# Attention with rotated keys and a two-expert router on 8 cores: turned maxima as whole-array products, projections side by side, router logits with the values, and keys' waves added by GpSimd from a table

## The chip, the cores and the metric

The kernel runs on the 8 cores of one Trainium2 chip, in one launch and with no traffic between cores. The metric is the device time in microseconds of the slowest core. Five engines work in a core, each through its own list of instructions in order: TensorE (PE in the rows, its weight loads PEld), VectorE (DVE), ScalarE (ACT), GpSimd (POOL), and SyncE (SP), which here only issues DMAs. They wait for one another on semaphores.

## The reference

```python
xn = layernorm(x)                                    # x: 1 x 2048 x 128
q, k, v = split(xn @ w_qkv.T)                        # 16 heads of 64
fenc = fourier @ w_fproj.T + b_fproj                 # 2048 x 64, the same for every head
q = q * cos + rotate_half(q) * sin + fenc
k = k * cos + rotate_half(k) * sin + fenc
attn = softmax(q @ k.T * 64 ** -0.5)
a = (attn @ v) @ w_out.T + b_out
gates = softmax(xn @ w_router.T)                     # 8 experts, the two best kept
# each expert takes at most 320 tokens, counted in order of position; gates renormalised
y = sum_e combine[:, e] * (silu(xn @ w_gate.T) @ w_down[e].T)
return x + a + y
```

All of it is float32. `fenc`, the "waves", depends on the position alone and not on the head or its weights.

## The kernel before

Each core owns 256 of the 2048 queries and computes keys and values for all tokens itself. The 16 heads are 8 **pairs** (one head in partitions 0 to 63, the other in 64 to 127). The attention of a pair takes 8 **turns** of two blocks of 128 keys, so there are 64 turns, numbered 0 to 63 through the whole program; turn t belongs to pair t // 8. A turn is one event `S` (16 score products, then the `Exp` on ScalarE into `probs`), and on even turns two events `O` (16 matmul records together, values times probabilities). GpSimd adds up `probs` (`add_up`, L285, L301) for the denominators: seven adds and a `fold` (L307) a pair; in the last pair VectorE does it.

The order is written out in `make_plan` (L98): it gives each event a turn, and each engine walks through the same list and does its own part of each event. While pair p is attended to, the keys of pair p + 1 are made, in four **chunks** c of 512 tokens:

- `kk`: TensorE projects the keys of a chunk into one of two banks (`k_bank`), VectorE multiplies by the sines into `k_sin` (L823) and by the cosines in place (L824), SyncE issues four DMAs that move `k_sin` into `k_turn` with even and odd rows swapped (L362).
- `kf`: TensorE adds the waves into the bank (`waves`, a 98-row product, L575), VectorE adds `k_turn` (L831), ScalarE casts to `kh` (L666). `kl` (L832): VectorE takes the rest into `kl`. Scores are three products of high and low parts; a bank is free for the next chunk but one only after `kl`.
- `mx` (L495): TensorE multiplies 128 own queries with a chunk of `kh` into a bank of the **ring** (three banks, filled and emptied in order; each fill waits until the fill three places ahead of it was read, and the first `mx` of two also makes room for the second), VectorE reduces it to row maxima (L848). After the 16 of a pair, `mneg` (L853) holds the negated maxima. `mq` (L502): TensorE turns them into rows by four half-array products with the identity (8 matmul records), ScalarE casts them to `mq` (L684). The first `S` of a pair waits for that cast.
- `qp`, `qs`, `ql`: the queries of the next pair; TensorE projects, VectorE rotates (L842, L843), GpSimd adds twice (L932, L934), ScalarE casts `qh` (L679), GpSimd takes the rest (L938). `wh`, `wl`: its weights in two parts (L628, L921).
- `v`: values of a group of two pairs, two blocks of 128 tokens a ring fill (L689). `den` and `pj`: denominators and the output projection of the pair before, `pj` as two ring fills, one for each head (L541), which VectorE adds to `acc` (L892).
- `lg` (L508): router logits, 48 products of 8 columns in turns 51 to 55; `lt`, `rank`, `ct`, `hd`, `ex`: the experts, in turns 56 to 61.

`START` is the written-out order ahead of turn 0.

```python
for ev in EVENTS: ...        # each engine: its own part of every event, in this order
rows[t] = sorted(rows[t], key=lambda ev: ev[0] != "mx")     # last turn of a pair: maxima ahead of S
plan[t] = rows.get(t, []) + cols.get(t, []) + full.get(t, [])
```

Of the kernel before, what the change touches and what calls it, by code (L numbers as in the profile page):

```python
# [45 lines left out]
ROWS = (TOP, BOT)  # L46
QSETS = 3
# [16 lines left out]

def mx_events(p, c, i):
    return [("mx", p, c, i, h) for h in range(2)]
# [20 lines left out]
QUERY_AT = -11  # L87
WEIGHTS_AT, NEXT_WEIGHTS_AT = -13, -10
MAX_AT = ((-8, 0, 0), (-7, 0, 1), (-6, 1, 0), (-5, 1, 1), (-4, 2, 0), (-3, 2, 1), (-2, 3, 0), (-1, 3, 1))
# [4 lines left out]
EXPERT_AT = {("gh",): 44, ("gl",): 44, ("lg", 0): 51, ("lg", 1): 53, ("lg", 2): 55, ("lg", 3): 55, ("lt",): 56, ("rank", 0): 56, ("rank", 1): 56,  # L94
# [3 lines left out]
def make_plan():  # L98
# [15 lines left out]
    for p in range(PAIRS):  # L114
        b = TURNS * p
        last = p == PAIRS - 1
        at(cols, b + TURNS, "oc", p)
        at(cols, b + TURNS - last, "fold", p)
        at(cols, b + (TURNS if last else DEN_AT), "den", p)
# [4 lines left out]
        for s, c, i in FIRST_MAX_AT if p == 1 else MAX_AT:  # L124
            for ev in mx_events(p, c, i):
                at(rows, b + s, *ev)
        for h in range(2):
            at(rows, b + (TURNS + 2 if last else PROJ_AT), "pj", p, h)
    for p in range(1, PAIRS):
        b = TURNS * p  # L130
        for kind in ("qp", "qs", "ql"):
            at(full, max(b + QUERY_AT, 0), kind, p)
# [4 lines left out]
    for p in range(1, PAIRS):  # L137
        at(full, TURNS * p + MAX_TURNED_AT, "mq", p)
    for g in range(PAIRS // GROUP):
        for s in range(BLOCKS // V_BLOCKS):  # L140
            at(full, GROUP * TURNS * (g - 1) + 1 + 2 * s if g else FIRST_VALUES_AT[s], "v", g, s)
# [3 lines left out]
    cols[ALL].sort(key=lambda ev: (ev[0] != "O" or ev[1] == ALL - 1, ev[0] != "den", ev[0] != "O"))  # L145
# [30 lines left out]
def block_kernel(nc, x_in, w_in, wv_in, wf_in, wo_in, bo_in, wr_in, wg_in, wd_in, cos_in, sin_in, swapped_in, four_in,  # L176
                 ident_in, tri_in, earlier_in, out):
    with ExitStack() as ctx:
# [25 lines left out]
        wvh, wvl = sb("wvh", [P, PAIRS * P], F32R), sb("wvl", [P, PAIRS * P], F32R)  # L204
# [3 lines left out]
        q_turn, q_sum, fenc = (sb(n, [P, OWN]) for n in ("q_turn", "q_sum", "fenc"))  # L208
# [3 lines left out]
        mparts, mneg = sb("mparts", [P, 2 * OWN_BLOCKS, CHUNKS]), sb("mneg", [P, 2 * OWN_BLOCKS])  # L212
        inverse = sb("inverse", [P, OWN_BLOCKS, 2])
# [27 lines left out]
        ident_here, gate_here, router_here, route_here = sem("ident_here"), sem("gate_here"), sem("router_here"), sem("route_here")  # L241
# [70 lines left out]
        def _(sp):  # L312
# [33 lines left out]
            load(w_raw[:, :], w_in[1], w_here)  # L346
            load(wg[:, :], wg_in, gate_here)
            load(wr[:, :], wr_in, router_here)
            load(swapped[:, :], swapped_in, swapped_here)
            for ev in EVENTS:  # L350
# [30 lines left out]
        def _(pe):  # L381
# [40 lines left out]
            def values(t):  # L422
# [3 lines left out]
                if p % GROUP == 0:  # L426
                    wait_read(pe, ("v", g, n))
# [9 lines left out]
            def waves(to, at):  # L437
                return mm(to, wf[0:FROWS, :], four[0:FROWS, at], start=False, stop=False)

            def fill(ev):  # L440
# [20 lines left out]
                elif kind == "fe":  # L461
                    pe.wait_ge(wf_done, 1)
                    pe.wait_ge(four_done, 1)
                    last = mm(to[:, 0:OWN], wf[0:FROWS, :], four[0:FROWS, 0:OWN])
# [19 lines left out]
                elif kind == "v":  # L484
# [5 lines left out]
                    w = slice(GROUP * P * g, GROUP * P * (g + 1))  # L490
                    for j in range(V_BLOCKS):
                        b = V_BLOCKS * s + j
                        at = slice(P * b, P * (b + 1))
                        last = three(to[:, GROUP * P * j:GROUP * P * (j + 1)], xh[:, at], xl[:, at], wvh[:, w], wvl[:, w])
# [7 lines left out]
                elif kind == "mq":  # L502
                    pe.wait_ge(mneg_ready, ev[1] + 1)
                    for i_q in range(OWN_BLOCKS):
                        for h in range(2):
                            n = OWN_BLOCKS * h + i_q
                            last = mm(to[ROWS[h], P * i_q:P * (i_q + 1)], mneg[:, n:n + 1].to_broadcast([P, DH]), ident[:, :])
                elif kind == "lg":  # L508
                    for j in range(PER):
                        at = slice(P * (PER * ev[1] + j), P * (PER * ev[1] + j + 1))  # L510
                        last = three(to[:, EXPERTS * j:EXPERTS * (j + 1)], xh[:, at], xl[:, at], wr_high[:, :], wr_low[:, :])
# [14 lines left out]
                elif kind == "den":  # L526
                    p = ev[1]
                    pe.wait_ge(folded, p + 1)
                    final = p == PAIRS - 1
                    for i_q in range(OWN_BLOCKS):  # L530
                        for h in range(2):
                            last = halves(to[:, 2 * i_q + h:2 * i_q + h + 1], sums[:, p % 2, h, 0, P * i_q:P * (i_q + 1)], ones[:, 0:1],
                                          start=(i_q == 0 and h == 0), stop=not final)
                    if final:
                        pe.wait_ge(exp_done, ALL)
# [5 lines left out]
                elif kind == "pj":  # L541
                    _, p, h = ev
                    if p == 0:
                        pe.wait_ge(wo_here, 16)
                    pe.wait_ge(o_copied, p + 1)
                    for i in range(OWN_BLOCKS):
                        last = mm(to[:, D * i:D * (i + 1)], o_raw[ROWS[h], P * i:P * (i + 1)], wo[ROWS[h], p, :])
                last.then_inc(filled, 1)

            for ev in EVENTS:  # L550
# [5 lines left out]
                elif kind == "O":  # L556
                    values(ev[1])
                elif kind in READER:
# [16 lines left out]
                elif kind == "kf":  # L575
# [16 lines left out]
        def _(act):  # L592
# [11 lines left out]
            def handle(ev):  # L604
# [411 lines left out]
```

## Time and profile before

| what | value |
|---|---|
| median of 3 runs | 314.21 us (313.1 to 314.69) |
| profiled execution, its own time | 314.43 us |
| its span on the slowest core (core 1) | 312.6 us |
| spans of the cores | 307.5 to 312.6 us |
| TensorE matmul busy | 281.4 us, 90% |
| VectorE busy | 205.6 us, 66% |
| GpSimd busy | 157.9 us, 50% |
| ScalarE busy | 129.7 us, 41% |

Busy times overlap between engines, and a matmul's end is modelled with the length of its pipeline in it, so that the distance between starts, and not a duration, says what a matmul costs in a stream. The chain that ended last gives TensorE 71% of the span, VectorE 9%, ScalarE 6%, DMAs 4% and GpSimd 3%.

### The profile page before, as it was taken

Reading aid. Unit: us, or ns where it says so; the run is one execution under the profiler, and the core shown is the slowest. Engines: PE = TensorE matmul, PEld = TensorE weight load, DVE = VectorE, ACT = ScalarE, POOL = GpSimd, SP = SyncE. Lnnn points to the kernel's source line nnn. Section 1 sums busy time; section 2 is a strip of 40 time slices with the busy share of each in tenths; the row PEclk is TensorE's granted clock in tenths of the full one; section 3 lists DMA queues with packets and bytes.
Section 4 is the critical chain, followed back from the end, with each engine's and each line's share of the span. In section 5 each row is a group of like instructions: output and inputs, shape, how many; then the busy total and the mean of one; then the engine's idle time right before and its main releaser. Section 6 shows DMA issues by size and latency. Waiting matters only on the chain.

```text
span 312.6 us, 6403 instructions; the slowest of 8 cores (307.5 to 312.6 us)
## 1 busy us (share of the span) xinstructions
PE 281.4 (90%) x2494; PEld 209.2 (67%) x2494; DVE 205.6 (66%) x421; ACT 129.7 (41%) x202; POOL 157.9 (50%) x101
## 2 busy tenths in 40 slices
PE   7577987799898999999999999999999999997994
PEld 7454555567676767776777677767676777864653
DVE  1854655667667886788678677766876676067582
ACT  1457342325353444354534553364435334231211
POOL 0242202356747685778568856885697657400000
PEclk9978999699999999999999999999999999697899
DMA  6992002501224121112111311131111110000000
GB/s 119 300 283 107 0 1 61 142 17 36 59 60 156 34 63 35 36 34 61 34 36 36 77 32 30 43 77 31 30 45 34 35 29 8 2 0 2 0 2 18
DMA packets 10573, 17.21 MB, mean 55 GB/s; under 512 B 2630, under 2 KB 4264, under 8 KB 10288
## 3 DMA queue, kind: packets, MB, share of 16 engines
q1 hardware_dynamic: 10544, 16.81, 20.5%
q8 instruction: 20, 0.33, 0.5%
q14 instruction: 9, 0.07, 0.1%
HBM read 9.33 MB, written 0.13 MB: 30 GB/s over the span
## 4 chain that ended last, share of the span: by engine, by line
PE 71%; DVE 9%; ACT 6%; DMA 4%; POOL 3%; issue 3%; SPq 1%; DVEq 0%; ACTq 0%
PE ring L383 22%; PE scores_at L383 21%; PE oT L383 17%; PE k_bank L383 11%; DMA probs<-in_x 3%; DVE mparts L848 3%; POOL sums L301 2%; ACT probs L601 2%; DVE acc L892 1%; ACT v L689 1%; ACT probs L639 1%; DMA k_turn<-k_sin 1%; SPq L314 1%; DVE cos L751 1%; DVE k_bank L831 1%
## 5 line engine op out<-in xcount | busy, mean ns | idle before, releaser
L301 POOL TENSOR_TENSOR sums<-sums,probs 128x1024 f32<-128x1024 f32 x42 | 100.2, 2387 | 37.8 <-ACT probs L601 37.1
L848 DVE TENSOR_REDUCE mparts<-ring 128x1 f32<-128x512 f32 x128 | 82.4, 685 | 52.4 <-PE ring L383 51.1
L601 ACT ACTIVATE probs<-scores_at 128x1024 f32<-128x1024 f32 x64 | 65.8, 1027 | 77.5 <-PE scores_at L383 75.5
L383 PE MATMUL oT<-probs,v 128*64 128x256 f32 x512 | 64.1, 393 | 0.0
L383 PEld LDWEIGHTS oT<-probs,v 128*64 128x64 f32 x512 | 34.6, 140 | 22.0 <-issue 8.1
L383 PE MATMUL scores_at<-qh,kh 64*128 64x256 f32 x256 | 43.5, 337 | 3.5 <-ACT probs L601 3.5
L383 PEld LDWEIGHTS scores_at<-qh,kh 64*128 64x128 f32 x256 | 24.8, 190 | 18.4 <-issue 9.9
L383 PE MATMUL ring<-kh,qh 64*128 64x512 f32 x128 | 28.4, 438 | 9.6 <-DVE acc L892 4.0
L383 PE MATMUL scores_at<-ql,kh 64*128 64x256 f32 x256 | 36.8, 284 | 0.0
L383 PE MATMUL scores_at<-mq,share 64*128 64x256 f32 x256 | 36.8, 284 | 0.0
L383 PE MATMUL scores_at<-qh,kl 64*128 64x256 f32 x256 | 36.7, 283 | 0.0
L666 ACT CAST kh<-k_bank 128x512 fp32r<-128x512 f32 x32 | 18.8, 587 | 40.7 <-DVE k_bank L831 38.2
L301 POOL TENSOR_TENSOR sums<-probs 128x1024 f32<-128x1024 f32 x7 | 16.7, 2385 | 21.4 <-ACT probs L601 21.4
L383 PEld LDWEIGHTS scores_at<-ql,kh 64*128 64x128 f32 x256 | 25.2, 193 | 0.1
L383 PEld LDWEIGHTS scores_at<-qh,kl 64*128 64x128 f32 x256 | 25.0, 192 | 0.0
L383 PEld LDWEIGHTS scores_at<-mq,share 64*128 64x128 f32 x256 | 25.0, 191 | 0.0
L831 DVE TENSOR_TENSOR k_bank<-k_bank,k_turn 128x512 f32<-128x512 f32 x28 | 19.4, 692 | 7.3 <-DMA k_turn<-k_sin 4.7
L383 PEld LDWEIGHTS ring<-kh,qh 64*128 64x128 f32 x128 | 12.5, 185 | 17.1 <-issue 6.2
L824 DVE TENSOR_TENSOR k_bank<-k_bank,cos 128x512 f32<-128x512 f32 x32 | 22.0, 689 | 0.8 <-PE k_bank L383 0.8
L689 ACT COPY v<-ring 128x512 f32<-128x512 f32 x32 | 18.6, 588 | 8.9 <-PE ring L383 8.8
L921 POOL TENSOR_TENSOR wl<-w_raw,wh 128x384 fp32r<-128x384 f32 (+1 forms) x8 | 8.6, 1070 | 22.0 <-ACT wh L628 22.0
L383 PE MATMUL ring<-wvh,xh 128*128 128x256 f32 x64 | 19.5, 305 | 0.0
(136 smaller groups left out, 453.3 us busy)
## 6 DMA issues: line engine op xcount, KB each, us to landing
k_turn<-k_sin SPq DMA_DIRECT2D x112, 64.0 KB, 2.1
w_raw<-in_w SPq DMA_DIRECT2D x6, 192.0 KB, 2.6
probs<-in_x SPq DMA_DIRECT2D x4, 256.0 KB, 7.1
cos<-in_cos SPq DMA_DIRECT2D x4, 256.0 KB, 7.6
sin<-in_sin SPq DMA_DIRECT2D x4, 256.0 KB, 9.1
swapped<-in_swapped SPq DMA_DIRECT2D x1, 1024.0 KB, 12.7
wd<-in_wd SPq DMA_DIRECT2D x1, 1024.0 KB, 5.3
probs<-in_four SPq DMA_DIRECT2D x4, 196.0 KB
```

The costliest lines, as they stand in the source:

```text
L301: eng.tensor_tensor(to, to if n > 1 else old, new, ALU.add).then_inc(summed, 1)
L314: sp.dma_start(dst, src).then_inc(s, 16)
L383: return pe.matmul(o, l, r, start=start, stop=stop, skip_group_check=True)
L601: act.activation(probs[:, t % SLOTS, :, :, :].rearrange("p a b c -> p (a b c)"), scores_at[:, :, :].rearrange("p a b -> p (a b)"), ACT.Exp ...
L639: ins = act.activation(x[:, b, :], x[:, b, :], ACT.Identity, scale=stats[:, 2, b:b + 1], bias=stats[:, 3, b:b + 1])
L666: act.copy(kh[p % 2][:, CHUNK * c:CHUNK * (c + 1)], k_banks[n % 2][:, :]).then_inc(k_high_done, 1)
L689: act.copy(v[g % 2][:, V_BLOCKS * s:V_BLOCKS * (s + 1), :], to[:, :]).then_inc(emptied["act"], 1)
L751: ins = dve.tensor_tensor(beats[:, :, e, some], gates[:, :, some], this, op)
L824: dve.tensor_tensor(k, k, cos[:, at], ALU.mult).then_inc(k_roped, 1)
L831: dve.tensor_tensor(k, k, k_turns[n % 2][:, :], ALU.add).then_inc(k_summed, 1)
L848: dve.tensor_reduce(mparts[:, OWN_BLOCKS * h + i_q, c:c + 1], to[:, :], AX.X, ALU.max).then_inc(emptied["dve"], 1)
L921: pool.tensor_tensor(wl[p % 2][:, some], w_raw[:, some], wh[p % 2][:, some].bitcast(F32), ALU.subtract).then_inc(wl_done, 1)
```

## The change

- **Turned maxima.** ScalarE first spreads the maxima to two 128 x 128 tiles (new event `me`, `mwide`); TensorE turns them with two whole-array products instead of four half-array ones.
- **Projections side by side.** The two heads' `pj` products alternate, so that neighbouring products use different halves of the array's rows, and `pj` goes ahead of `S` in its turn.
- **Router with the values.** The router's 8 columns are appended to the value weights. The last group's values are made one block at a time, 264 columns a product, with two ScalarE copies for each of 16 ring fills. `lg` and its 48 products go.
- **Waves from a table.** `fe` now makes the waves of all four chunks (`fenc` 128 x 2048, chunks 1 to 3 in turns 7, 9, 11). For pairs 3 to 7 the product of the waves goes; GpSimd adds the table to `k_turn` (new event `kw`, 20 in all) and VectorE's sum waits for that.
- **Order.** For those pairs `kf` is a turn or so nearer to the pair, `kl` goes to the head of a turn, and four `mx` stand in the last turn, ahead of `S`. ScalarE's cast of `qh` comes a turn after GpSimd's adds (`qs`). In the last pair GpSimd does adds 59 to 61. `dn` (the denominators' folded part) is split from the last `den`, and the last `O` goes ahead of the rest. `START` is reordered. `wd` is loaded at turn 52 into the space of `swapped`.

```diff
+def adder(t):
+    n = t - TURNS * (PAIRS - 1)
+    return "dve" if n in (1, 2, TURNS - 2) else "pool"
...
-QUERY_AT = -11
+QUERY_AT, QUERY_HIGH_AT, QUERY_LOW_AT = -11, -10, -9
+TABLED = 3
+TABLED_TURNED_AT, TABLED_LEFT_AT = (-8, -6, -4, -2), (-7, -5, -3, -1)
+TABLED_MAX_AT = ((-7, 0, 0), (-6, 0, 1), (-5, 1, 0), (-4, 1, 1), (-3, 2, 0), (-2, 2, 1), (-1, 3, 0), (-1, 3, 1))
...
+            if p < TABLED:
+                at(full, b + (WAVES_AT, FIRST_WAVES_AT)[p == 1][c], "kf", p, c)
+                at(full, b + (LEFT_AT, FIRST_LEFT_AT)[p == 1][c], "kl", p, c)
+            else:
+                at(rows, b + TABLED_TURNED_AT[c], "kw", p, c)
+                at(full, b + TABLED_TURNED_AT[c], "kf", p, c)
+                at(rows, b + TABLED_LEFT_AT[c], "kl", p, c)
...
-            rows[t] = sorted(rows[t], key=lambda ev: ev[0] != "mx")
+            rows[t].sort(key=lambda ev: ev[0] not in ("mx", "kl"))
+
+        rows.get(t, []).sort(key=lambda ev: ev[0] != "pj")
...
                 elif kind == "mq":
-                    pe.wait_ge(mneg_ready, ev[1] + 1)
+                    pe.wait_ge(mwide_ready, ev[1] + 1)
                     for i_q in range(OWN_BLOCKS):
-                        for h in range(2):
-                            n = OWN_BLOCKS * h + i_q
-                            last = mm(to[ROWS[h], P * i_q:P * (i_q + 1)], mneg[:, n:n + 1].to_broadcast([P, DH]), ident[:, :])
+                        last = mm(to[:, P * i_q:P * (i_q + 1)], mwide[:, i_q, :], ident[:, :])
...
                     for i in range(OWN_BLOCKS):
-                        last = mm(to[:, D * i:D * (i + 1)], o_raw[ROWS[h], P * i:P * (i + 1)], wo[ROWS[h], p, :])
+                        for h in range(2):
+                            last = mm(slot(("pj", p, h))[:, D * i:D * (i + 1)], o_raw[ROWS[h], P * i:P * (i + 1)], wo[ROWS[h], p, :])
+                            if i == OWN_BLOCKS - 1:
+                                last.then_inc(filled, 1)
...
-                elif kind == "kf":
+                elif kind == "kf" and ev[1] < TABLED:
...
+                elif kind == "me":
+                    act.wait_ge(mneg_ready, ev[1] + 1)
+                    if ev[1]:
+                        act.wait_ge(filled, is_full(("mq", ev[1] - 1)))
+                    for i_q in range(OWN_BLOCKS):
+                        ins = act.copy(mwide[:, i_q, :].rearrange("p (h r) -> p h r", h=2),
+                                       mneg[:, :].rearrange("p (h i) -> p h i", i=OWN_BLOCKS)[:, :, i_q:i_q + 1].to_broadcast([P, 2, DH]))
+                    ins.then_inc(mwide_ready, 1)
...
+                        act.copy(v[g % 2][:, s, :], to[:, 0:GROUP * P])
+                        act.copy(logits[:, s, :], to[:, GROUP * P:GROUP * P + EXPERTS]).then_inc(emptied["act"], 1)
...
-                    dve.wait_ge(k_waved, n + 1)
-                    dve.wait_ge(turn_here[n % 2], 64 * ((n - CHUNKS) // 2 + 1))
+                    if p < TABLED:
+                        dve.wait_ge(k_waved, n + 1)
+                        dve.wait_ge(turn_here[n % 2], 64 * ((n - CHUNKS) // 2 + 1))
+                    else:
+                        dve.wait_ge(k_fenced, n + 1 - CHUNKS * TABLED)
                     dve.tensor_tensor(k, k, k_turns[n % 2][:, :], ALU.add).then_inc(k_summed, 1)
...
-                if kind == "S" and ev[1] < TURNS * (PAIRS - 1):
+                if kind == "S" and adder(ev[1]) == "pool":
                     add_up(pool, ev[1])
...
+                elif kind == "kw":
+                    _, p, c = ev
+                    n = CHUNKS * p + c
+                    k = k_turns[n % 2][:, :]
+                    if p == TABLED:
+                        wait_read(pool, ("fe", c))
+                    pool.wait_ge(turn_here[n % 2], 64 * ((n - CHUNKS) // 2 + 1))
+                    pool.tensor_tensor(k, k, fenc[:, CHUNK * c:CHUNK * (c + 1)], ALU.add).then_inc(k_fenced, 1)
```

How the order moves, at three places. First GpSimd in pair 2, from turn 19 to the fold in turn 24, before:

```order
L921 TENSOR_TENSOR wl0<-w_raw,wh0 128x384
L301 TENSOR_TENSOR sums<-sums,probs 128x1024 x2
L932 TENSOR_TENSOR q_sum<-q_sum,q_turn 128x256
L934 TENSOR_TENSOR q_sum<-q_sum,fenc 128x256
L938 TENSOR_TENSOR ql1<-q_sum,qh1 128x256
L301 TENSOR_TENSOR sums<-sums,probs 128x1024 x2
L307 TENSOR_TENSOR sums<-sums 128x2x256
```

The same stretch of the changed program:

```order
L977 TENSOR_TENSOR wl0<-w_raw,wh0 128x384
L985 TENSOR_TENSOR k_turn0<-k_turn0,fenc 128x512
L337 TENSOR_TENSOR sums<-sums,probs 128x1024 x2
L996 TENSOR_TENSOR q_sum<-q_sum,q_turn 128x256
L998 TENSOR_TENSOR q_sum<-q_sum,fenc 128x256
L985 TENSOR_TENSOR k_turn1<-k_turn1,fenc 128x512
L337 TENSOR_TENSOR sums<-sums,probs 128x1024 x2
L1002 TENSOR_TENSOR ql1<-q_sum,qh1 128x256
L985 TENSOR_TENSOR k_turn0<-k_turn0,fenc 128x512
L343 TENSOR_TENSOR sums<-sums 128x2x256
```

The table's adds (`k_turn` with `fenc`) of chunks 2 and 3, and chunk 0 of the next pair, stand between the adds of turns 19 to 23; chunk 3's stands behind adds 20 and 21 and both adds of the queries.

Second TensorE at the end of pair 2, from the values of turn 22 (`oT`) over `mx` (`ring<-kh1,qh0`) to the scores of turn 23, before:

```order
L383 MATMUL oT<-probs,v1 64x256 [waits ring_read_act,exp_done]
L383 MATMUL oT<-probs,v1 64x256 x3
L383 MATMUL ring1<-kh1,qh0 128x512 [waits ring_read_act,ring_read_dve]
L383 MATMUL ring2<-kh1,qh0 128x512 [waits ring_read_dve]
L383 MATMUL scores_at<-qh2,kh0 128x256 [waits exp_done]
```

And now:

```order
L420 MATMUL oT<-probs,v1 64x256 [waits ring_read_act,exp_done]
L420 MATMUL oT<-probs,v1 64x256 x3
L420 MATMUL ring2<-kh1,qh0 128x512 [waits k_high_done,ring_read_act,ring_read_dve]
L420 MATMUL ring0<-kh1,qh0 128x512 [waits ring_read_dve]
L420 MATMUL ring1<-kh1,qh0 128x512 [waits ring_read_dve]
L420 MATMUL ring2<-kh1,qh0 128x512 [waits ring_read_dve]
L420 MATMUL scores_at<-qh2,kh0 128x256 [waits exp_done]
```

All four products with chunk 3 now stand between the values of turn 22 and the scores of turn 23, and the first of them waits for the chunk's cast (`k_high_done`), which before was waited for ahead of turn 22's values.

Third ScalarE from turn 20 to turn 22, before (`kh` chunk 2, then the queries' cast, a value copy, and two `Exp`):

```order
L601 ACTIVATE probs<-scores_at 128x1024 x2
L666 CAST kh0<-k_bank1 128x512
L679 CAST qh2<-q_sum 128x256
L689 COPY v0<-ring2 128x512
L601 ACTIVATE probs<-scores_at 128x1024 x2
```

And now, from the `Exp` of turn 21:

```order
L647 ACTIVATE probs<-scores_at 128x1024
L739 COPY v0<-ring0 128x512
L647 ACTIVATE probs<-scores_at 128x1024
L707 CAST kh0<-k_bank1 128x512
L720 CAST qh2<-q_sum 128x256
L647 ACTIVATE probs<-scores_at 128x1024
L726 COPY mwide<-mneg 128x128 x2
```

The queries' cast has gone behind the `Exp` of the next turn, together with the cast of chunk 3.

## Rows read from the trace of the kernel before

**Rows 1.** The page: the span and the busy times.
```profile
span 312.6 us, 6403 instructions; the slowest of 8 cores (307.5 to 312.6 us)
PE 281.4 (90%) x2494; PEld 209.2 (67%) x2494; DVE 205.6 (66%) x421; ACT 129.7 (41%) x202; POOL 157.9 (50%) x101
```

**Rows 2.** Windows: from:to, length, busy PE, PEld, DVE, ACT, POOL, clock, DMA.
```profile
0.00:49.66 49.66, 38.16 (x183) 27.88 (x183) 26.58 (x81) 22.85 (x47) 10.09 (x16) 0.93 0.47 127
...
115.94:236.14 120.20, 115.82 (x1146) 87.39 (x1145) 89.77 (x160) 56.08 (x82) 85.41 (x51) 1.00 0.17 41
236.14:272.15 36.01, 34.27 (x333) 26.99 (x331) 21.16 (x39) 13.70 (x21) 22.80 (x11) 0.95 0.10 23
```

**Rows 3.** The chain of waits from turn 32 on: start, length, what.
```profile
178.54 1.15 PE scores_at L383 x15
179.69 0.23 PE ring L383 x2
179.92 1.88 PE oT L383 x16
...
183.17 1.12 PE k_bank L383 x4
184.29 0.70 PE ring L383 x6
...
199.14 0.69 PE k_bank L383 x3
```

**Rows 4.** Timeline at turn 35, the projection: start, length, what [idle before].
```profile
189.65 0.71 PE L383 MATMUL ring<-wo,o_raw 64*128 64x128 f32 x7
190.29 1.25 DVE L892 SCALAR_TENSOR_TENSOR acc<-ring,inverse,acc 128x128 f32<-128x128 f32 x4 [0.67 <-PE ring L383]
190.95 0.51 PE L383 MATMUL ring<-kh,qh 64*128 64x512 f32 x2 [0.59 <-DVE acc L892]
```

**Rows 5.** Timeline at turn 38, ScalarE behind the queries.
```profile
202.85 0.41 ACT L679 CAST qh<-q_sum 128x256 fp32r<-128x256 f32 x1 [2.30 <-POOL q_sum L934]
...
204.72 0.39 PE L383 MATMUL scores_at<-qh,kh 64*128 64x256 f32 x2 [0.33 <-ACT probs L601]
```

**Rows 6.** Groups of instructions: count, busy us, mean ns, idle before.
```profile
L301 POOL TENSOR_TENSOR sums<-sums,probs 128x1024 f32<-128x1024 f32 x42 | 100.2, 2387 | 37.8 <-ACT probs L601 37.1
L848 DVE TENSOR_REDUCE mparts<-ring 128x1 f32<-128x512 f32 x128 | 82.4, 685 | 52.4 <-PE ring L383 51.1
L601 ACT ACTIVATE probs<-scores_at 128x1024 f32<-128x1024 f32 x64 | 65.8, 1027 | 77.5 <-PE scores_at L383 75.5 <-DVE sums L301 2.0
...
L831 DVE TENSOR_TENSOR k_bank<-k_bank,k_turn 128x512 f32<-128x512 f32 x28 | 19.4, 692 | 7.3 <-DMA k_turn<-k_sin 4.7 <-PE k_bank L383 2.6
...
L666 ACT CAST kh<-k_bank 128x512 fp32r<-128x512 f32 x32 | 18.8, 587 | 40.7 <-DVE k_bank L831 38.2 <-PE k_bank L383 1.6
...
L307 POOL TENSOR_TENSOR sums<-sums 128x512 f32<-128x512 f32 x7 | 8.9, 1275 | 0.5
L921 POOL TENSOR_TENSOR wl<-w_raw,wh 128x384 fp32r<-128x384 f32 x7 | 7.0, 1004 | 13.8 <-ACT wh L628 13.8
...
L934 POOL TENSOR_TENSOR q_sum<-q_sum,fenc 128x256 f32<-128x256 f32 x8 | 5.8, 727 | 0.6
```

**Rows 7.** Timeline at turns 55 and 56: the logits and what follows.
```profile
268.06 0.25 PE L383 MATMUL ring<-wr_high,xl 128*128 128x8 f32 x1
268.17 0.34 PE L383 MATMUL ring<-wr_high,xh 128*128 128x8 f32 x1
...
272.15 3.34 PE L383 MATMUL oT<-probs,v 128*64 128x256 f32 x16
```

**Rows 8.** Windows around two falls of the clock (columns as in rows 2).
```profile
50.80:55.50 4.70, 2.40 (x22) 1.70 (x21) 1.56 (x3) 2.16 (x4) 1.98 (x3) 1.00 0.29 76
...
57.90:60.90 3.00, 2.95 (x11) 2.66 (x12) 1.73 (x3) 0.59 (x1) 0.71 (x1) 0.50 0.75 207
```

**Rows 9.** Timeline at the end.
```profile
305.85 1.11 PE L383 MATMUL ring<-ones,probs 128*64 128x1 f32 x32
```

More of the change, by code:

```diff
@@ L117, in make_plan @@
         at(cols, b + TURNS, "oc", p)
-        at(cols, b + TURNS - last, "fold", p)
-        at(cols, b + (TURNS if last else DEN_AT), "den", p)
+        if last:
+            at(full, ALL - 1, "fold", p)
+            at(cols, ALL, "dn")
+            at(cols, ALL, "den", p)
+        else:
+            at(cols, b + TURNS, "fold", p)
+            at(cols, b + DEN_AT, "den", p)
         at(full, b + WEIGHTS_AT, "wh", p)
@@ L130, in make_plan @@
         b = TURNS * p
-        for kind in ("qp", "qs", "ql"):
-            at(full, max(b + QUERY_AT, 0), kind, p)
+        at(full, max(b + QUERY_AT, 0), "qp", p)
+        at(full, max(b + QUERY_AT, 0), "qs", p)
+        at(full, max(b + QUERY_HIGH_AT, 0), "qh", p)
+        at(full, max(b + QUERY_LOW_AT, 0), "ql", p)
     for p in range(1, PAIRS):
@@ L137, in make_plan @@
     for p in range(1, PAIRS):
+        at(cols, TURNS * p + MAX_TURNED_AT, "me", p)
+    for g in range(PAIRS // GROUP):
+        for s in range(BLOCKS // V_BLOCKS[g]):
+            at(full, GROUP * TURNS * (g - 1) + 1 + s * V_BLOCKS[g] // 2 * 2 if g else FIRST_VALUES_AT[s], "v", g, s)
+    for p in range(1, PAIRS):
         at(full, TURNS * p + MAX_TURNED_AT, "mq", p)
-    for g in range(PAIRS // GROUP):
-        for s in range(BLOCKS // V_BLOCKS):
-            at(full, GROUP * TURNS * (g - 1) + 1 + 2 * s if g else FIRST_VALUES_AT[s], "v", g, s)
+    for c in range(CHUNKS):
+        at(full, FENC_AT[c], "fe", c)
     for ev, t in EXPERT_AT.items():
         at(full, t, *ev)
-    cols[ALL].sort(key=lambda ev: (ev[0] != "O" or ev[1] == ALL - 1, ev[0] != "den", ev[0] != "O"))
+    order = [("O", ALL - 2), ("dn",), ("O", ALL - 1), ("den", PAIRS - 1), ("oc", PAIRS - 1)]
+    cols[ALL].sort(key=order.index)
     plan = {n - len(START): [ev] for n, ev in enumerate(START)}
@@ L332, in _ @@
             load_x(1)
+            load(wf_raw[0:FROWS, :], wf_in, wf_here)
             load_tables(0)
@@ L438, in waves, with folded_sums @@
                 return mm(to, wf[0:FROWS, :], four[0:FROWS, at], start=False, stop=False)
+            def folded_sums(p, to, stop):
+                pe.wait_ge(folded, p + 1)
+                for i_q in range(OWN_BLOCKS):
+                    for h in range(2):
+                        last = halves(to[:, 2 * i_q + h:2 * i_q + h + 1], sums[:, p % 2, h, 0, P * i_q:P * (i_q + 1)], ones[:, 0:1],
+                                      start=(i_q == 0 and h == 0), stop=stop)
+                return last
             def fill(ev):
@@ L489, in fill @@
                         wait_read(pe, ("xt", s // 2))
-                    w = slice(GROUP * P * g, GROUP * P * (g + 1))
-                    for j in range(V_BLOCKS):
-                        b = V_BLOCKS * s + j
+                    wide = GROUP * P + (EXPERTS if g == LAST_GROUP else 0)
+                    w = slice(GROUP * P * g, GROUP * P * g + wide)
+                    for j in range(V_BLOCKS[g]):
+                        b = V_BLOCKS[g] * s + j
                         at = slice(P * b, P * (b + 1))
-                        last = three(to[:, GROUP * P * j:GROUP * P * (j + 1)], xh[:, at], xl[:, at], wvh[:, w], wvl[:, w])
+                        last = three(to[:, wide * j:wide * (j + 1)], xh[:, at], xl[:, at], wvh[:, w], wvl[:, w])
                 elif kind == "mx":
@@ L527, in fill @@
                     p = ev[1]
[L528 to L535, printed above, removed]
+                    if p < PAIRS - 1:
+                        last = folded_sums(p, to, True)
+                    else:
                         for j in range(TURN):
@@ L542, in fill @@
                     _, p, h = ev
+                    if h:
+                        return
                     if p == 0:
@@ L995 @@
     }
-    order = ["x", "w", "wv", "wf", "wo", "bo", "wr", "wg", "wd", "cos", "sin", "swapped", "four", "ident", "tri", "earlier"]
+    order = ["x", "w", "wv", "wf", "wo", "bo", "wg", "wd", "cos", "sin", "swapped", "four", "ident", "tri", "earlier"]
     feeds = []
```

99 lines of the change are left out of this document (50 added, 49 removed).

## The prediction

> **What bounds the kernel now.** Read the page first: TensorE is busy 281.4 of 312.6 us, VectorE 205.6, GpSimd 157.9 [rows 1]. Then the windows. From turn 16's keys to the end of turn 47 (four pairs, 115.94 to 236.14) TensorE is busy 115.8 of 120.2 us at the full clock, GpSimd 85.4 [rows 2]. So a pair takes 30.05 us, 28.95 of them TensorE's, and GpSimd has some 8.7 us spare. The chain of waits gives the prices in a stream [rows 3]: scores of a turn 1.15 us, values of two turns 1.88, two maxima products 0.23, a chunk of keys 1.12 with the waves and 0.69 without, six value or query products 0.70. What TensorE waits for in these pairs is short: the projection's bank (0.59 us of idle at turn 35, [rows 4]) and an `Exp` behind ScalarE's cast of `qh`, which had waited 2.30 us for GpSimd (0.33 us of idle at turn 38, [rows 5]).
>
> All sums are against the profiled execution, 314.43 us for a span of 312.6; it is 0.2 us above the median of the runs, 314.21.
>
> **What the change takes off TensorE.** (1) Waves of pairs 3 to 7: 1.12 - 0.69 = 0.43 us a chunk [rows 3], 20 chunks, 8.6 us. (2) Projections: 0.6 us from 189.65 to the end of the second half today [rows 4]; if alternating halves overlap as the two heads' scores do, 0.2 us less a pair; and with the scores next in line VectorE's 1.25 us of reading no longer holds `mx`: 0.6 less. (3) Turned maxima: two products of 128 columns for four half-array ones, at most 0.15 us a pair. (4) Router: 48 products, 0.11 us apart at full clock [rows 7], half of them in turns 51 and 53 (2.7 us); the last 24 stand in turn 55, where the second dozen runs from 268.17 at half clock, as do the scores of turn 56 and its values, which take 3.34 us and not 1.88 [rows 3, 7]. (5) The later `qh` cast: 0.4 us a pair. The 264-column products cost 8 columns more in 256, nothing to see; the 12 further value fills' copies lie on ScalarE, 41% busy [rows 1].
>
> **What it adds to GpSimd, the term that decides.** A table add is one 128x512 add out of SBUF; the nearest row is the fold, same engine and size, 1.28 us [rows 6]. That is the value I take; from both sides it is bounded by the 128x256 add (0.73) and the 128x1024 one (2.39). Four a pair make 5.3 us with gaps of some 0.06. GpSimd's work for a pair becomes 7 x 2.45 + 4 x 1.34 + 1.34 + 1.06 + 3 x 0.79 = 27.3 us, and it is in order, with the keys of the next pair now behind it.
>
> Walk through a pair with 0 at the end of turn 19's scores. The prices are those of rows 3 and 6; about 0.1 us for a handover.
> - GpSimd: `Exp` 19 ends at 1.15; add 19 to 3.6, `wl` 4.7, table 2 to 6.0, adds 20 and 21 to 10.9, two query adds 12.5, table 3 at 13.9. VectorE's sum to 14.6, ScalarE's cast to 15.3, so TensorE may start `mx` of chunk 3 at 15.4.
> - TensorE: turn 19 after its scores: `mx` 0.23, a wait of 0.87 for the bank (`kl` 1 is behind the four reads of the projection on VectorE), keys 0.69, values 0.70, scores 1.15. Turn 20: 0.23 + 1.88 + 1.15. Turn 21: a wait of 0.65 for chunk 2's cast, 0.23 + 0.70 + 0.69 + 0.70, scores 1.15. Turn 22: 0.23 + 1.88. It arrives at 13.1 and **waits 2.25 us**.
> - Then `mx` 0.23, and a second wait: three banks, and VectorE does `kl` 0.69 and one reduction 0.69 first: 1.2 us. Then 0.23, the scores of turn 23 1.15, keys 0.69, values 0.70, and a third wait, for the `Exp`, ScalarE's two spreading copies (taken as 0.28 each, between nothing and the 0.59 of a 128x512 cast), the turning, and the cast of `mq`, which has nothing behind it to hide it: 1.1 us in all. In turn 25 0.65 more for chunk 0, which comes behind add 23.
>
> The work of a pair is 28.1 us by these prices today; less 1.72, 0.15 and 0.2 it is 26.1. The waits sum to 6.7. **A pair takes 32.8 us, where it took 30.05.** GpSimd itself idles for some 5.5 us of it, since add 23 must wait for `Exp` 23, which is behind those `mx`. The loop of GpSimd alone (`Exp` 23 to table 3 of the next pair, 25.0 us, then sum, cast, `mx`, `kl`, reduction, `mx`, scores and `Exp` again, 5.6) gives a floor of 30.6, whatever TensorE does. So the waves that leave TensorE give back nothing in these four pairs.
>
> **The sum.**
> - Start: `xh`, `xl` and the maxima come ahead of normalising casts and table loads, one value fill leaves, and the last maxima no longer alternate with value copies. Today 49.66 us go before the first scores [rows 2], 38.16 of them with TensorE busy. I take -3.5, between 0 and -6 (half of the 11.5 idle).
> - Turns 8 to 15: pj and qh -1.2, three table fills +0.7 (three of at most 0.25), the `mq` wait with nothing behind it +0.0 to 0.4: -0.5 (0 to -1.5).
> - Turns 16 to 47: 4 x (32.8 - 30.05) = +11.0; at the floor +2.2.
> - Turns 48 to 56: today 36.0 [rows 2]. By the same walk without values, `wl` and queries: 33.4, -2.6.
> - From turn 57: values of turns 54 and 55 at full clock -1.4; the routing starts earlier but waits again at `den` and the projection -0.4; last `O` ahead of the 32 denominator records that take 1.11 us today [rows 9] and the projection -0.75: -2.5. GpSimd's adds 59 to 61 at 2.39 instead of 1.2 lie beside the experts' products.
> - Together +1.9: 316.3 us at the full clock.
>
> **The clock.** It falls today after a stretch with waits: TensorE is busy 2.40 of 4.70 us from 50.8 on, and three microseconds later the clock is 0.50, which is 1.2 GHz [rows 8]. The end of a tabled pair has 3.4 us of waits around 0.23 of work. A fall there would hit the scores of turn 23, the keys and values: scores +1.15, the next ones about +0.95, 2.1 us, since the rest lies where GpSimd is waited for. Five such ends, and I count one fall: **318.4 against the profiled execution, 318.2 against the median; I say 318.** The Trainium skill warns against this (TensorE: Matmul & The Clock Gate, section "HAM oscillation — how this bites in real kernels"): pauses between bursts of products return the array to the slow clock, so that every burst begins cold. By that rule all five ends fall, and it is the second rival below; rows 8 agree with it for one place.
>
> **Rivals.**
> - A, GpSimd's queue is absorbed (faster). Place: `mx` of chunk 3 in turns 23, 31, 39, 47. The waits that I added hang on one another; if GpSimd is ready some 2 us earlier, because the waits at the bank and the reads overlap with its idle time, a pair comes to about 30.6. Then 4 x 0.55 in place of 11.0, and the sum is -6.9: **307.5**. It decides once a pair is under 32.3 us, where the gains elsewhere (9.1 us over four) balance. For it speaks that GpSimd has 30.05 - 21.4 us spare today; against it that the spare time lies in turns 24 and 25 and not before chunk 3.
> - B, the clock falls at every tabled end: 316.3 + 5 x 2.1 = **326.8**. For it [rows 8]; against it that today's 0.6 us waits [rows 4] bring no fall.
> - C, the pairs gain and the start gives nothing, since the first key transfer and not TensorE sets turn 1: floor pairs +2.2, turns 48 to 56 -2.6, end -1.0, or 313.0: no difference to see.
> - That the change does not do what it says: the order of the changed program has the waves' products of pairs 3 to 7 and the 48 logit products gone. I give that no chance.
>
> **How the numbers follow.** No change is what lies within 0.5%, 1.6 us, about what a measurement of this kernel can tell. Forecast (keys late, few falls, 314 to 321): 0.45, of which 0.07 end within 1.6 us. A (303 to 312.5): 0.37. B (322 to 328): 0.13. C: 0.05. Faster 0.37, same 0.12, slower 0.51. The range leaves out 0.2, half on either side: the low end takes A with the larger start gain less the tail, 304, the high end most of B, 325. The likeliest case's own range is 314 to 321.
>
> **What the changed profile would show.** Right: idle on TensorE of about 2 us ahead of `ring<-kh,qh` at pair ends, put down to ScalarE's `kh` cast, and `kh` waiting for VectorE's sum and that for GpSimd's `k_turn` add; that add near 1.28 us, 20 times; pairs of 32 to 33 us; GpSimd busy near 190 us (157.9, 25.6 for the table and 7.2 for the adds 59 to 61); no half clock at turn 56; the clock at or near 1.00 in at least four of the five ends. Wrong: pairs of 30 us or less, `kh` there ahead of TensorE, or GpSimd's table add well under 1.28. If the first scores come before 44 us or after 49, the start's term is mis-sized.

## The result, and the profile after

The changed kernel takes 319.81 us, median of four runs (318.55 to 322.11). The kernel before, on the same chip, took 314.45 us, median of four (313.1 to 316.41). The ratio is 1.0174, with a 95% interval of 1.0093 to 1.0255: **slower, by 5.4 us**; whether by more than 2% the interval leaves open. The profiled execution took 319.39 us for a span of 317.4; before, the span was 312.6 [rows 1], so 4.8 us are to be found.

The page of the changed kernel: the span, each engine's busy time, the granted clock in 40 slices, the shares of the chain that ended last, and the five groups that matter here (line, engine, operation, shapes, count | busy us, mean ns | idle before, what ended it).

```profile
span 317.4 us, 6260 instructions; the slowest of 8 cores (311.5 to 317.4 us)
PE 275.2 (87%) x2397; PEld 203.9 (64%) x2397; DVE 205.7 (65%) x418; ACT 136.1 (43%) x240; POOL 187.9 (59%) x123
...
PEclk9779998699999999997999799999997899979899
...
PE 60%; DVE 14%; POOL 10%; ACT 8%; issue 4%; DMA 2%; SPq 1%; DVEq 0%; POOLq 0%; ACTq 0%
...
L337 POOL TENSOR_TENSOR sums<-sums,probs 128x1024 f32<-128x1024 f32 x45 | 107.1, 2381 | 58.8 <-ACT probs L647 44.8
...
L420 PE MATMUL ring<-kh,qh 64*128 64x512 f32 x128 | 29.8, 456 | 16.7 <-ACT kh L707 9.3
...
L707 ACT CAST kh<-k_bank 128x512 fp32r<-128x512 f32 x32 | 18.8, 587 | 43.8 <-DVE k_bank L887 42.2
L887 DVE TENSOR_TENSOR k_bank<-k_bank,k_turn 128x512 f32<-128x512 f32 x28 | 19.5, 697 | 23.4 <-POOL k_turn L985 19.0
...
L985 POOL TENSOR_TENSOR k_turn<-k_turn,fenc 128x512 f32<-128x512 f32 x20 | 25.5, 1277 | 0.0
```

Two numbers beside those of [rows 1]: TensorE's work fell by 6.2 us (281.4 to 275.2), and the span grew by 4.8. The products are gone, as the change says; TensorE stands still for 11.0 us more than it did. The groups name for what: 9.3 of the 16.7 us of idle ahead of the maxima's products were ended by ScalarE's cast of `kh`; 42.2 us ahead of that cast by VectorE's sum; 19.0 ahead of that sum by GpSimd's add from the table. These waits aren't all new. Ahead of the same maxima products TensorE idled 9.6 us before, 4.0 of them for VectorE's reading of the projection, and ahead of the sum VectorE idled 7.3 us, none of it for GpSimd; but ScalarE waited 38.2 us for that sum before, too [rows 6]. The last row has 0.0 in its idle column: GpSimd never waited for a transfer or a product before a table add, it was always still busy with what stood ahead of it in its queue.

The windows of core 2 (the slowest), one row a stretch as in [rows 2]; the stretches from 111.30 to 244.70 are turns 16 to 47, four pairs with the table.

```profile
80.90:111.30 30.40, 29.31 (x286) 22.29 (x287) 22.61 (x42) 15.62 (x25) 21.09 (x12) 1.00 0.17 39
111.30:144.30 33.00, 29.05 (x279) 21.96 (x279) 23.18 (x42) 14.66 (x22) 25.82 (x17) 0.98 0.18 45
144.30:177.60 33.30, 29.29 (x279) 22.25 (x279) 22.42 (x39) 14.52 (x22) 25.79 (x16) 0.96 0.17 39
177.60:211.10 33.50, 29.52 (x280) 22.56 (x280) 22.45 (x41) 15.23 (x32) 25.80 (x16) 0.96 0.16 38
211.10:244.70 33.60, 29.44 (x279) 22.32 (x279) 23.12 (x42) 15.64 (x35) 26.46 (x17) 0.95 0.15 33
244.70:280.00 35.30, 28.40 (x273) 20.89 (x275) 21.18 (x38) 14.41 (x25) 26.57 (x15) 0.94 0.19 53
280.00:317.40 37.40, 32.29 (x302) 20.83 (x299) 21.82 (x61) 9.47 (x12) 7.51 (x4) 0.91 0.01 4
```

The pair before the table (turns 8 to 15) takes 30.4 us; every pair with it takes 33.0 to 33.6, and GpSimd's busy time in one goes from 21.1 to 25.8 us. Both engines idle in these pairs, TensorE some 4 us and GpSimd some 7.5: neither is full, and each waits for the other at a set place. The rows with the table hold slow stretches of the clock (0.95 to 0.98), which are taken apart further down.

Where the 4.8 us lie is read by setting the start of the same `Exp`s side by side in the two traces (turns 0, 7, 15, 47 and 56 and the span's end; slowest core of each):

| stretch | before | after | difference | forecast |
|---|---|---|---|---|
| start to the first `Exp` | 52.48 | 48.81 | -3.67 | -3.5 |
| turns 0 to 7 | 33.02 | 32.07 | -0.95 | 0 |
| to turn 15 | 30.49 | 30.43 | -0.06 | -0.5 |
| to turn 47 (four pairs) | 120.26 | 133.42 | **+13.16** | +11.0 |
| to turn 56 | 36.02 | 35.09 | -0.93 | -2.6 |
| from turn 56 to the end | 40.3 | 37.6 | -2.75 | -2.5 |
| falls of the clock, not placed | | | | +2.1 |
| span | 312.6 | 317.4 | +4.8 | +4.0 |

One core stands for each kernel here, and where the clock falls differs from core to core. The row to turn 47 is 132.5 to 133.7 us on all cores. The first two rows vary more: on the mean of the eight cores they are -3.0 and -2.0.

**The end of a pair.** Timeline of core 2, turns 21 to 24 (start, length, what, idle before it and what ended it). Rows of GpSimd, VectorE, ScalarE and TensorE are shown, and others between them are left out.

```profile
134.30 2.39 POOL L337 TENSOR_TENSOR sums<-sums,probs 128x1024 f32<-128x1024 f32 x1 [0.42 <-ACT probs L647]
...
136.65 0.74 POOL L996 TENSOR_TENSOR q_sum<-q_sum,q_turn 128x256 f32<-128x256 f32 x1
...
137.15 1.95 PE L420 MATMUL oT<-probs,v 128*64 128x256 f32 x16
137.25 1.29 DVE L904 TENSOR_REDUCE mparts<-ring 128x1 f32<-128x512 f32 x2 [0.56 <-PE ring L420]
137.47 0.73 POOL L998 TENSOR_TENSOR q_sum<-q_sum,fenc 128x256 f32<-128x256 f32 x1
...
138.16 1.26 POOL L985 TENSOR_TENSOR k_turn<-k_turn,fenc 128x512 f32<-128x512 f32 x1
...
139.38 2.35 POOL L337 TENSOR_TENSOR sums<-sums,probs 128x1024 f32<-128x1024 f32 x1
139.45 0.70 DVE L887 TENSOR_TENSOR k_bank<-k_bank,k_turn 128x512 f32<-128x512 f32 x1 [0.91 <-POOL k_turn L985]
...
140.19 0.59 ACT L707 CAST kh<-k_bank 128x512 fp32r<-128x512 f32 x1 [2.13 <-DVE k_bank L887]
...
140.80 0.69 DVE L893 TENSOR_TENSOR kl<-k_bank,kh 128x512 fp32r<-128x512 f32 x1 [0.65 <-ACT kh L707]
...
140.91 0.51 PE L420 MATMUL ring<-kh,qh 64*128 64x512 f32 x2 [1.82 <-ACT kh L707]
...
142.17 0.50 PE L420 MATMUL ring<-kh,qh 64*128 64x512 f32 x2 [0.75 <-DVE mparts L904]
...
144.30 1.02 ACT L647 ACTIVATE probs<-scores_at 128x1024 f32<-128x1024 f32 x1 [3.23 <-PE scores_at L420]
...
145.41 2.37 POOL L337 TENSOR_TENSOR sums<-sums,probs 128x1024 f32<-128x1024 f32 x1 [3.67 <-ACT probs L647]
```

Read it from the table add of 138.16 down. GpSimd comes to it after an add of exponentials (2.39) and two query adds (0.74, 0.73), with no idle between. It ends at 139.42; VectorE's sum follows at 139.45, ScalarE's cast at 140.19, TensorE's maxima at 140.91 after **1.82 us of idle**. Not all of this is GpSimd's. VectorE had stood idle for 0.91 us ahead of its sum: until 138.54 it was at two reductions of its own, which stand ahead of the sum in its list. With the table add long done, the sum could have started 0.91 us sooner and no more; some 0.9 us of TensorE's wait would be left, since the sum and the cast for chunk 3 now stand in the turn right ahead of the products that need them. On all eight cores VectorE's idle at this place is 0.91 to 0.97 us. The second pair of maxima products waits 0.75 us for a bank that VectorE must read, and VectorE is behind `kl`. Now the last row: GpSimd itself stands idle for **3.67 us** before 145.41 (3.02 on core 7, where the clock stayed), since the `Exp` it adds needs the maxima it was late for. So the two engines hold each other up in turn, and GpSimd's spare time lies behind the point where it is needed. The same wait stands at turn 55 on core 2 (1.71 us) and at turn 23 on core 7 (1.87 us).

**The clock.** Windows of core 2 over the same place (columns as in [rows 2], the granted clock third from last):

```profile
139.00:141.00 2.00, 0.18 (x4) 0.12 (x2) 0.90 (x2) 0.81 (x2) 2.00 (x2) 1.00 0.43 131
141.00:143.00 2.00, 1.25 (x12) 0.89 (x14) 2.00 (x4) 0.07 (x1) 0.73 (x1) 0.92 0.00 0
143.00:145.00 2.00, 2.00 (x14) 1.68 (x13) 1.16 (x3) 0.70 (x1) 0.00 (x0) 0.50 0.00 0
```

TensorE was nearly idle in the first window and partly in the second; in the third it is busy throughout, at 0.50, which is 1.2 GHz. The scores of turn 23 fall into it. Turns 31 and 47 have such a fall on core 2 too, and one stands behind turn 55. Turn 39 has none, after waits of 1.83 and 0.76 us there:

```profile
208.50:211.00 2.50, 1.74 (x21) 1.26 (x19) 2.50 (x5) 0.00 (x0) 0.63 (x1) 1.00 0.00 0
211.00:215.00 4.00, 3.49 (x33) 2.91 (x31) 1.85 (x4) 2.46 (x8) 2.84 (x2) 1.00 0.16 37
```

So on core 2 four of the five ends have a fall, and on all cores together 33 of 40.

At the switch from turn 55 to 56 the router's products are gone and the half clock is not. Windows of core 2 and then of core 7, the latter from the `Exp` of turn 55 to that of 56:

```profile
279.50:283.00 3.50, 3.50 (x20) 1.71 (x16) 0.00 (x0) 1.02 (x1) 0.93 (x1) 0.55 0.00 0
```

```profile
271.12:276.49 5.37, 3.31 (x22) 2.85 (x24) 0.84 (x4) 1.78 (x5) 3.63 (x2) 0.50 0.00 2
```

The values of turns 54 and 55 still take 3.36 us on core 2, where they took 3.34 before [rows 7].

### The profile page after: what moved, and what is told of

It is laid out like the page before. It is cut to its first block, busy times and chain, and to the rows that moved or that the text cites. A ratio compares the mean times of both kernels' runs of the same rounds, so it can differ in the third digit from the quotient of the medians.

```text
span 317.4 us, 6260 instructions; the slowest of 8 cores (311.5 to 317.4 us)
## 1 busy us (share of the span) xinstructions
PE 275.2 (87%) x2397; PEld 203.9 (64%) x2397; DVE 205.7 (65%) x418; ACT 136.1 (43%) x240; POOL 187.9 (59%) x123
## 4 chain that ended last, share of the span: by engine, by line
PE 60%; DVE 14%; POOL 10%; ACT 8%; issue 4%; DMA 2%; SPq 1%; DVEq 0%; POOLq 0%; ACTq 0%
PE scores_at L420 19%; PE ring L420 18%; PE oT L420 15%; PE k_bank L420 9%; POOL sums L337 6%; DVE mparts L904 3%; POOL k_turn L985 2%; DVE kl L893 2%; DVE k_bank L887 2%; ACT probs L647 2%; DVE acc L948 2%; ACT probs L685 2%; ACT kh L707 1%; DMA probs<-in_x 1%; POOL q_sum L996 1%
## 5 line engine op out<-in xcount | busy, mean ns | idle before, releaser
L337 POOL TENSOR_TENSOR sums<-sums,probs 128x1024 f32<-128x1024 f32 x45 | 107.1, 2381 | 58.8 <-ACT probs L647 44.8
L420 PE MATMUL ring<-kh,qh 64*128 64x512 f32 x128 | 29.8, 456 | 16.7 <-ACT kh L707 9.3
L420 PE MATMUL scores_at<-qh,kl 64*128 64x256 f32 x256 | 37.9, 286 | 0.0
L420 PE MATMUL scores_at<-mq,share 64*128 64x256 f32 x256 | 37.8, 286 | 0.0
L420 PE MATMUL scores_at<-ql,kh 64*128 64x256 f32 x256 | 37.6, 285 | 0.0
L707 ACT CAST kh<-k_bank 128x512 fp32r<-128x512 f32 x32 | 18.8, 587 | 43.8 <-DVE k_bank L887 42.2
L893 DVE TENSOR_TENSOR kl<-k_bank,kh 128x512 fp32r<-128x512 f32 x28 | 19.3, 689 | 13.1 <-ACT kh L707 12.9
L420 PEld LDWEIGHTS scores_at<-mq,share 64*128 64x128 f32 x256 | 26.1, 195 | 0.0
L420 PEld LDWEIGHTS scores_at<-qh,kl 64*128 64x128 f32 x256 | 25.8, 193 | 0.0
L985 POOL TENSOR_TENSOR k_turn<-k_turn,fenc 128x512 f32<-128x512 f32 x20 | 25.5, 1277 | 0.0
L337 POOL TENSOR_TENSOR sums<-probs 128x1024 f32<-128x1024 f32 x7 | 16.7, 2392 | 14.3 <-ACT probs L647 14.3
L876 DVE TENSOR_TENSOR k_sin<-k_bank,swapped 128x512 f32<-128x512 f32 x28 | 19.1, 682 | 6.5 <-PE k_bank L420 6.5
```

What stands on the lines that cost most here:

```text
L337: eng.tensor_tensor(to, to if n > 1 else old, new, ALU.add).then_inc(summed, 1)
L420: return pe.matmul(o, l, r, start=start, stop=stop, skip_group_check=True)
L707: act.copy(kh[p % 2][:, CHUNK * c:CHUNK * (c + 1)], k_banks[n % 2][:, :]).then_inc(k_high_done, 1)
L876: dve.tensor_tensor(k_sins[n % 2][:, :], k, swapped[:, at], ALU.mult).then_inc(k_sined, 1)
L893: dve.tensor_tensor(kl[p % 2][:, at], k_banks[n % 2][:, :], kh[p % 2][:, at].bitcast(F32), ALU.subtract).then_inc(k_rest_done, 1)
L985: pool.tensor_tensor(k, k, fenc[:, CHUNK * c:CHUNK * (c + 1)], ALU.add).then_inc(k_fenced, 1)
```

## The experiments

No further kernel was run. What stands in for experiments is one comparison that the profiled executions hold in themselves, and it settles one question of two. The other stays argued, and edits that would settle it are given.

**Settled by comparing cores: what a fall of the clock costs.** The eight cores run the same program at the same time, and in the first pair with the table some have the fall and some don't. First, windows of core 7 from `Exp` to `Exp` of turns 15, 23 and 31:

```profile
107.98:140.35 32.37, 28.38 (x279) 21.43 (x279) 22.67 (x41) 14.65 (x22) 25.80 (x16) 1.00 0.18 46
140.35:173.43 33.08, 29.12 (x279) 22.07 (x279) 23.17 (x42) 14.65 (x23) 25.82 (x16) 0.97 0.17 39
```

and the same on core 1:

```profile
110.91:144.26 33.35, 29.36 (x279) 22.27 (x279) 23.18 (x42) 14.65 (x23) 25.79 (x16) 0.96 0.18 44
144.26:177.55 33.29, 29.31 (x279) 22.31 (x279) 22.66 (x40) 14.53 (x22) 25.81 (x16) 0.96 0.16 39
```

The first row of each is the same 279 products: 32.37 us at a clock of 1.00, 33.35 at 0.96. Cores 4, 5 and 7 take 32.39, 32.39 and 32.37; cores 0, 1, 2, 3 and 6 take 33.20, 33.35, 32.99, 32.97 and 33.25. Before the change, all eight take 29.98 to 30.01. So **the pair without a fall is 32.4 us, and by turn 23's `Exp` the fall has added 0.6 to 1.0.** TensorE's busy time explains it: 29.36 - 28.38 = 0.98 us on core 1. The other 2.4 us (32.37 - 30.0) stand at full clock, and no clock is their cause.

That is not the whole price, since the slow stretch goes on behind this `Exp` (145 to 148.5 on core 2 still has 0.85). Over both rows core 1 takes 66.64 us and core 7 65.45: 1.2 us more, where core 1 has two falls and core 7 one. Turns 0 to 7 show a whole fall inside one window, on cores 7, 1 and 2:

```profile
47.91:77.55 29.64, 26.80 (x241) 20.49 (x242) 20.42 (x34) 13.86 (x21) 18.63 (x12) 1.00 0.30 79
```

```profile
49.61:80.48 30.87, 28.03 (x241) 21.82 (x242) 20.42 (x34) 13.96 (x22) 18.64 (x12) 0.94 0.29 75
```

```profile
48.81:80.88 32.07, 29.18 (x241) 22.82 (x242) 20.42 (x34) 14.05 (x21) 18.66 (x12) 0.89 0.28 73
```

The same 241 products take 29.6 us with no slow stretch, 30.9 with one, and 32.1 with one twice as long. **A whole fall costs some 1.2 us**, in these turns as over the two pairs.

The fall itself in finer windows of core 7, around the ends of turn 23 (clock stays) and turn 31 (clock falls):

```profile
137.00:138.50 1.50, 0.51 (x2) 0.21 (x2) 0.99 (x2) 0.78 (x2) 1.43 (x1) 1.00 0.14 52
138.50:140.00 1.50, 1.13 (x16) 1.09 (x18) 1.50 (x3) 0.00 (x0) 0.00 (x0) 1.00 0.00 0
140.00:141.50 1.50, 1.50 (x13) 1.24 (x10) 1.11 (x4) 1.15 (x3) 0.04 (x1) 1.00 0.00 0
...
170.00:171.50 1.50, 0.76 (x4) 0.44 (x6) 1.50 (x3) 0.14 (x1) 0.79 (x1) 1.00 0.00 0
171.50:173.00 1.50, 1.50 (x18) 1.46 (x16) 1.50 (x3) 0.00 (x0) 0.00 (x0) 0.55 0.00 0
173.00:174.50 1.50, 1.50 (x7) 1.08 (x6) 0.21 (x2) 1.07 (x2) 0.00 (x0) 0.50 0.00 0
```

The waits ahead are nearly the same, 1.87 and 0.75 us at turn 23, 1.84 and 0.74 at turn 31, and the fall comes at the one end and not at the other.

**Not run, and left open.** That GpSimd's queue ahead of chunk 3's table add is the cause of the 2.4 us rests on the chain of releasers read above and on the walk in the prediction that gave nearly the same waits; it is argued, not shown by an experiment. The timeline itself bounds it: of the 1.82 us, 0.91 can come back by a faster GpSimd, and the rest has a rival that came with the same change, the new order, in which VectorE's sum of chunk 3 stands one turn later than it did, behind that turn's reductions. A second rival is that four maxima products now stand in the last turn with three banks to go round and `kl` ahead of the reductions (the 0.75 us). The edits below were neither built nor run. With the last chunk's table add one turn earlier, the queue's share of some 0.9 us should go, and what stays is the order's:

```
-                at(rows, b + TABLED_TURNED_AT[c], "kw", p, c)
+                at(rows, b + TABLED_TURNED_AT[c] - (c == 3), "kw", p, c)
```

With two more adds of each pair on VectorE, GpSimd reaches the table add sooner by another way, at the price of VectorE's reads coming later:

```
+    if 2 * TURNS <= t < TURNS * (PAIRS - 1):
+        return "dve" if t % TURNS in (4, 5) else "pool"
```

And the table left out, and with it the new order of the keys' events, which hangs on the same constant, would say what the rest of the change is worth by itself:

```
-TABLED = 3
+TABLED = PAIRS
```

An estimate from the table of stretches: what stands outside the four pairs sums to -8.4 us (4.8 - 13.2), although turns 48 to 55 hold waits of the table too, so the kernel without the table may well beat both. No run bears it out. How the start's 3.7 us and the end's 2.75 divide among the parts of the change was not separated either.

## Why the prediction was right, and where it missed

The forecast was 318 us, slower, and the kernel takes 319.8; the span's difference was put at +4.0 and is +4.8. The waits it named are in the trace, in the order it gave. That the number came so close is in part luck: over the four pairs it had +11.0 at the full clock and +2.1 for one fall, 13.1 together, and 13.16 was measured. But at the full clock four pairs like the first make 129.6 us (4 x 32.4), +9.3 against 120.26, and the falls are the other 3.8. A pair was forecast too long and the falls too few, and the two errors cancelled. By its own steps:

- **GpSimd's order, not its load, decides: in the main right.** A pair at full clock was 32.8, and is 32.4. By distances between starts, as the walk counts, the wait for chunk 3 was forecast at 2.25 and is 1.88 us on core 2 (137.15 to 140.91, less 1.88 for the values [rows 3]), and the ring's was 1.2 and is 1.03 (140.91 to 142.17, less 0.23). The bank's at `kl` 1 was 0.87; the idle row ahead of the keys at 127.09 says 0.67, the distance 0.94. What the walk left out is VectorE's own part of the first of these, the 0.9 us that would stand there with any GpSimd.
- **Two waits put too long.** The 0.65 us for chunk 2's cast in turn 21 and the 0.65 for chunk 0 in turn 25 were added in full; TensorE shows no idle above 0.05 us at either, and by distances between starts some 0.1 and 0.4 are there. In sum a pair has 4.0 us of idle and 28.4 of work by the rows of core 7 (32.37 and 28.38), where the walk had 6.7 and 26.1. A part of this shift is only the modelled end of a matmul, which makes work longer and waits shorter; the rest is that the waits were put too long and the work too short, which helped each other out.
- **The table add: right.** Estimated from the fold at 1.28 us [rows 6], it took 1.277. GpSimd's busy time was put near 190 and is 187.9.
- **The clock: missed twice, in opposite directions.** The step "Five such ends, and I count one fall" failed: core 2 has four. And the step "scores +1.15, the next ones about +0.95, 2.1 us" failed: a whole fall costs some 1.2. On core 2 the slow stretch is over before the next scores: they start at 147.71, and the products ahead of them are 0.12 us apart from 146.20 on, where they were 0.21 apart; so the +0.95 never came. Rival B was nearly right on how often, and at its price would have given 326.8. The Trainium skill (TensorE: Matmul & The Clock Gate, section "HAM oscillation — how this bites in real kernels") says of a loop that waits some 3 to 5 us for DMAs between its bursts that each burst begins cold. With the shorter waits here the trace agrees for core 2 at turn 23, with 0.50 at 143.00, and for core 7 at turn 31, but not for core 7 at turn 23 (1.00 at 137 to 141.5) nor for core 2 at turn 39 (1.00 at 208.5 to 215).
- **"Values of turns 54 and 55 at full clock -1.4": missed.** The logits are gone, but the clock still falls there, now behind a wait of 1.71 us before the last chunk's maxima, and the values take 3.36 us. The step from turn 55 to 56 still shortened, from 7.06 to 4.20 us on core 2, by the router's products that left and because the slow stretch came later there; on six of the eight cores it takes 5.4; but turns 48 to 55 took most of that back (28.96 to 30.89). Most of this in turn is the clock and not the waits: core 6, at 1.00 throughout from 243.06 to 272.51, takes 29.45 us for the same turns. So turns 48 to 56 gave -0.9 and not -2.6.
- **The start: right** (-3.67 for -3.5; -3.0 on the mean of the cores), and with it rival C fell. **Turns 0 to 7** were put at nothing and gave 0.95 on the cores compared, at nearly the same clock (0.90 and 0.89), for which no cause was isolated. On the mean of the cores they gave 2.0, as four of them have a slow stretch of half the length there now and cores 5 and 7 none. **Turns 8 to 15** gave nothing for the 0.5 forecast; `pj` takes 0.47 us from start to start, for some 0.4 expected, and where the rest went is not known.
- **The end: right** in sum (-2.75 for -2.5). From the `Exp` of turn 63 to the end it is 8.13 us before and 7.34 now, -0.8 as forecast for the last output. The other 2.0 are in part the clock: in the experts' stretch the half clock was there before (first row, core 1) and is there now (second row, core 2), but for half as long.

```profile
286.00:291.50 5.50, 5.50 (x20) 2.94 (x20) 3.08 (x13) 0.00 (x0) 0.00 (x0) 0.50 0.00 0
```

```profile
290.00:297.00 7.00, 5.75 (x34) 3.01 (x32) 6.72 (x14) 1.02 (x1) 2.37 (x1) 0.76 0.00 0
```

- **Rival A, GpSimd absorbed (a pair of 30.6): out.** Its spare time is where the prediction's argument against it had put it, after chunk 3: the 3.67 us of idle.

Two of the signs by which the prediction would have been right did not come: the clock near 1.00 in at least four of the five ends, and no half clock at turn 56.

The ending, from the timeline of core 2, shows the new order behind the 0.8 us: the last output product no longer stands behind the denominators' 32 records [rows 9], which run beside the copy.

```profile
311.26 1.06 PE L420 MATMUL oT<-probs,v 128*64 128x256 f32 x8
...
312.15 1.05 PE L420 MATMUL ring<-ones,probs 128*64 128x1 f32 x32
312.37 0.37 ACT L751 COPY o_raw<-oT 128x256 f32<-128x256 f32 x1 [1.33 <-PE oT L420]
...
313.13 0.72 PE L420 MATMUL ring<-wo,o_raw 64*128 64x128 f32 x8
```

## What to carry to other kernels

Work moved to an engine with spare time costs by its place in that engine's queue, not by its sum: walk one period and ask what stands ahead of the moved instruction and who is waiting for it, as here a 1.28 us add behind 3.9 us of others came too late on an engine that is 59% busy. Then ask what the waiting engine has ahead of it in its own list, because a faster helper gives back its idle time and no more, here 0.91 of 1.82 us. A pair became 2.4 us longer with the table and the new order together, and their shares were not tried apart. If the idle time of the "free" engine lies after the point of need, it doesn't count. And where a wait of 1 to 2 us is new on TensorE, count a fall of the clock at most of them (33 of 40 here), priced by comparing cores that have it with cores that don't, over a window that holds the whole slow stretch (1.2 us here).

## What was not expected of the hardware

That a fall of the clock comes on one core and not on another within one execution: 32.37 us on core 7 and 33.35 on core 1 for the same 279 products of the same pair, after the same waits (1.87 and 0.75 us on both).

The other lies in the timeline of core 2 during the experts' routing, on GpSimd and VectorE:

```profile
294.41 2.37 POOL L337 TENSOR_TENSOR sums<-sums,probs 128x1024 f32<-128x1024 f32 x1 [13.99 <-DVE sums L337]
294.60 0.17 DVE L826 TENSOR_REDUCE stats<-comb 128x2 f32<-128x16 f32 x1
294.80 2.01 DVE L827 TENSOR_SCALAR stats<-stats 128x2 f32<-128x2 f32 x1
296.84 0.17 DVE L828 RECIPROCAL stats<-stats 128x2 f32<-128x2 f32 x1
```

A VectorE operation on 128x2 elements takes 2.01 us, where its neighbours take 0.17 and it took 0.17 before the change. All eight cores show it, with 2.00 to 2.04 us now and 0.17 before. It ends at 296.81, with the 1024-wide add that GpSimd had started at 294.41 (ending 296.78). The reduce ahead of it, beside the same add, was not held. That the one waited for the other is read from their common end, and was not tried apart; here the 1.8 us lie beside the experts' products.
